# A fused attention layer on eight cores: own and odd sums in one run of columns, K scaled on ScalarE, low rank in two blocks, root transposed, order redrawn

## The chip, the cores and the metric

The kernel runs on the eight cores of one Trainium2 chip. The sixteen batches of the input are dealt out two to a core, and the cores exchange nothing. The metric is the device time of the slowest core in microseconds (us). Before the change the median of three runs is 148.67 us (148.65 to 149.37).

## The reference

Two blocks follow each other for each batch of 128 time steps and 512 channels. The first is an RWKV block with 32 heads of 16 channels, the second an attention over instance-normed channels.

```python
xa  = ln(x);  sx = previous(xa) - xa                      # previous time step, the state ahead of the first
xxx = tanh((xa + sx * maa_x) @ maa_w1).reshape(b, l, 5, 32)   # the low rank: five parts of 32
xm  = xa + sx * (maa_stack + einsum(xxx, maa_w2))         # five mixes: k, w, v, r, g
w   = exp(-exp(time_decay + tanh(xw @ td_w1) @ td_w2))
r, k, v = xr @ Wr.T, xk @ Wk.T, xv @ Wv.T;  g = silu(xg @ Wg.T)
for t: a = k_t v_t;  out_t = r_t (u * a + s);  s = a + w_t * s       # for each head, 16 x 16
x1  = x + groupnorm(out) * g @ Wo.T
x2  = x1 + sigmoid(xr2 @ Wfr.T) * (relu(xk2 @ Wfk.T) ** 2 @ Wfv.T)   # xk2, xr2: mixes of ln(x1)
A   = softmax((Wn inorm(x2) + bn) (Wm inorm(ctx) + bm));  out = Wo (Wl ctx + bl) A + bo + x2
```

## The kernel before

Each core holds both of its batches, 0 and 1, in SBUF; all data is float32. Channels lie on the partitions in four chunks of 128, and the 128 time steps are stored as 64 odd ones followed by 64 even ones. The state is not stepped through 128 times: two steps are taken together, so that a scan runs over 64 pairs.

The program is five lists of instructions, one for each engine, written as small generators ("streams") for one batch and one stage. A string for each engine (`ORDER_PE`, `ORDER_ACT`, `ORDER_DVE`, `ORDER_POOL`, `ORDER_SP`, L53 to L76) says which stream issues its next piece: `a0:4` is four pieces of stage a of batch 0. Engines take their list strictly in that order and wait for each other by semaphores. The stages that matter here are:

- `a`: layer norm, turning x to channels on partitions, the low rank and the five mixes, in the order v, k, w, r, g. VectorE makes the input `M0` of the low rank in four chunks, TensorE multiplies it with `W1` (L883) into parts of 96, 96 and 32 rows, ScalarE takes the tanh (L455, L459, L461) into `XX`, TensorE makes the mixes in pairs (v and k, then w and r, then g; L899), and VectorE does two passes over each (the one multiplies in PSUM, the other adds into `MX`; both are recorded at L595). The eighth such pass of a batch gives the mix r.
- `v`, `kr`, `g`, `w`: the projections (L870, through `out_chunk`) and the decay. The k projection waits for the mix r, as it writes to the PSUM bank that the mix r used. `KT` is K after ScalarE has copied it out of PSUM (L492).
- `vb`: V of batch 0 spread over partitions by TensorE (L935) and copied out by ScalarE (L472) and VectorE (L673).
- `s`: the state. For each of four chunks of each batch GpSimd (POOL) multiplies K and V for the odd and the even steps (L379, L392), the two are added (by VectorE for batch 0, by POOL at L397 for batch 1), VectorE scans (L708) and multiplies with R, and TensorE sums over the heads (L987).
- `own`: the part of `out` that comes from the same step (u times r times k) and the part of the even step that comes from the odd one. VectorE makes the products `RQ` in stream `q`: 128 columns of r times k, then 64 columns of r times the other step's k. TensorE sums each over a head's channels: the first with `HEADU`, a 0/1 matrix whose rows ScalarE has multiplied with u (L435), the second with the plain 0/1 matrix `HEAD`.
- `e`: the group norm's variance and its inverse root. The root comes out with time on the partitions and is turned by a matmul with the identity (L1003).
- `c` and `l`: output projection, second norm and feed-forward, then the attention. TensorE makes the scores (L1089), ScalarE the exponentials (L579), VectorE the maxima (L830) and the division (L838), TensorE turns the result (L858), ScalarE copies that out (L584), and TensorE multiplies it with the values (L870 with `GL`).

All loads are issued by SyncE in one fixed order: x, small vectors, W1, W2, the V weights, the decay weights, the K weights and the rest. A few dozen matmuls of the identity (`warm`, L1050) are issued early on TensorE.

Of the kernel before, what the change touches and what calls it, by code (L numbers as in the profile page):

```python
# [6 lines left out]
P = 128  # L7
BATCHES, L, E = 16, 128, 512
NB = BATCHES // CORES
C4 = E // P  # L10
H, S = 32, 16
# [46 lines left out]
)  # L58
ORDER_ACT = (
# [4 lines left out]
)  # L64
ORDER_DVE = (
# [5 lines left out]
)  # L71
ORDER_POOL = (
    "k:7 a0:1 a1:1 k:1 a1:1 a0:1 k:3 s0:4 f1:1 s0:5 f0:1 s0:1 s1:3 k:2 s1:11 c0:2 c1:2 l0:1 l1:1 "
)
ORDER_SP = (
    "load:14 v1:5 load:4 out0:2 out1:2 out0:1 out1:1 "  # L76
# [25 lines left out]
def rwkv_attention_kernel(nc, x, ctx, w8, w1, w2, td1, td2, wl1, vecs, st01, s0, u, out):  # L102
    with ExitStack() as es:
# [11 lines left out]
        W1 = sb("W1", [P, C4, 2 * P + DM])  # L115
# [14 lines left out]
        HEADU = sb("HEADU", [P, C4, P])  # L130
# [295 lines left out]
        def act_program(ac):  # L426
            w = Waits(ac)

            def stream_k():
# [3 lines left out]
                w.wait_ge(d_su, 32)  # L433
                for m in range(C4):
                    ac.activation(HEADU[:, m], flat(HEAD[:]), ACT.Copy, scale=U[:, m:m + 1]).then_inc(a_k, 1)  # L435
# [767 lines left out]
```

## Time and profile before

| what | value |
|---|---|
| median of the runs | 148.67 us |
| the profiled execution itself | 149.76 us |
| its slowest core's span, first to last instruction | 147.3 us |
| spans of the eight cores | 145.6 to 147.3 us |
| TensorE busy (matmuls) on the page | 132.3 us, 90% |
| VectorE busy | 107.4 us, 73% |
| GpSimd (POOL) busy | 64.3 us, 44% |
| ScalarE busy | 48.2 us, 33% |

The profile is of one execution. Its own time lies 2.46 us above the longest span. Views of the trace are of core 6, which had the longest span, where no other core is named; "PE" is TensorE, "PEld" its weight loads, "DVE" VectorE, "ACT" ScalarE, "POOL" GpSimd. Start times count from the first instruction of a core. A float32 matmul or weight load that the program issues once stands as two instructions in the trace, a turn (transpose) as one.

### The profile page before, as it was taken

To read this page: it belongs to the slowest core of one execution; us is meant where nothing else is said; L and a number is where in the kernel's file an instruction comes from. 1 tells how busy PE (TensorE), PEld (TensorE's weight loads), DVE (VectorE), ACT (ScalarE), POOL (GpSimd) and SP (SyncE) were. 2 spreads that over 40 slices of the span, in tenths; PEclk is the share of its full clock that TensorE was granted. 3 is DMA by queue.
4 is the path that set the end of the run, shared out by engine and by line. 5 is a ranking of instruction groups with operands and counts; after the bars stand their busy time and mean duration, and the time that the engine had idled before them with its cause. 6 is when DMAs were issued, how large, how long until landed. Compare 5 with 4: busy or idle time off the path is not lost.

```text
span 146.8 us, 2196 instructions; the slowest of 8 cores (145.6 to 147.3 us)
## 1 busy us (share of the span) xinstructions
PE 132.3 (90%) x848; PEld 96.6 (66%) x848; DVE 107.4 (73%) x192; ACT 48.2 (33%) x117; POOL 64.3 (44%) x64
## 2 busy tenths in 40 slices
PE   5969999999999999999845985989999999689992
PEld 5959998699999797955731323287445744256881
DVE  0578705966999999999999999995259502978631
ACT  0064210341413223479402044414030053258540
POOL 5450000007999999999999997000020200200000
PEclk9999999999999999999955599999999999999999
DMA  5899999200000599700298000000000000000112
GB/s 104 203 243 305 309 304 309 84 0 0 2 4 16 159 195 304 259 3 2 29 246 267 35 0 0 0 0 0 0 4 0 0 0 0 2 0 0 36 36 71
DMA packets 7280, 12.96 MB, mean 88 GB/s; under 512 B 867, under 2 KB 1635, under 8 KB 7270
## 3 DMA queue, kind: packets, MB, share of 16 engines
q1 hardware_dynamic: 7270, 12.82, 30.9%
q8 instruction: 6, 0.10, 0.3%
q14 instruction: 4, 0.03, 0.1%
HBM read 12.04 MB, written 0.79 MB: 87 GB/s over the span
## 4 chain that ended last, share of the span: by engine, by line
PE 45%; POOL 39%; DVE 5%; ACT 3%; DMA 3%; issue 2%; POOLq 1%; SPq 0%; DVEq 0%; ACTq 0%
PE PS L870 16%; POOL BV L379 13%; POOL BV L392 12%; POOL BV L397 6%; PE PS L1033 5%; PE PS L883 4%; PE PS L1089 3%; DMA X<-in_x 3%; PE PS L1041 3%; POOL RS L323 3%; PE PS L858 2%; PE PS L1012 2%; PE PS L899 2%; POOL KE L388 2%; PE PS L935 1%
## 5 line engine op out<-in xcount | busy, mean ns | idle before, releaser
L870 PEld LDWEIGHTS PS<-MX,W 128*128 128x128 f32 x256 | 29.4, 192 | 3.7 <-issue 3.5
L870 PE MATMUL PS<-MX,W 128*128 128x128 f32 x256 | 31.2, 278 | 0.0
L379 POOL TENSOR_TENSOR BV<-KT,VB 128x1008 f32<-128x1008 f32 x8 | 18.7, 2338 | 24.3 <-ACT KT L492 24.3
L392 POOL TENSOR_TENSOR BV<-KE,VB 128x1008 f32<-128x1008 f32 x8 | 19.7, 2458 | 0.1
L708 DVE TENSOR_TENSOR_SCAN BV<-PS,BV 128x512 f32<-128x512 f32 x16 | 18.6, 1206 | 0.2 <-POOL BV L397 0.2
L595 DVE TENSOR_TENSOR BV<-BV,PS 128x2048 f32<-128x2048 f32 x8 | 18.2, 2281 | 0.1
L320 POOL TENSOR_SCALAR RS<-MV 128x1 f32<-128x1 f32 x8 | 2.0, 248 | 37.2 <-DVE MV L603 37.1
L524 ACT ACTIVATE PS<-WP 128x512 f32<-128x512 f32 x8 | 4.8, 600 | 17.3 <-DVE BV L708 14.2
L595 DVE TENSOR_TENSOR PS<-PS,SX 128x512 f32<-128x512 f32 x10 | 6.9, 690 | 4.0 <-PE PS L899 4.0
L1050 PE MATMUL PS<-ID 128*128 128x128 f32 x48 | 8.2, 336 | 1.5 <-POOL HALF L336 1.5
L397 POOL TENSOR_TENSOR BV<-BV 128x1008 f32<-128x1008 f32 x4 | 9.3, 2335 | 0.3
L987 PE MATMUL PS<-BV,HEAD 128*32 128x512 f32 x64 | 9.4, 662 | 0.0
L830 DVE TENSOR_REDUCE SM<-PS 128x1 f32<-128x512 f32 x8 | 5.5, 681 | 4.6 <-PE PS L1089 4.6
L1050 PEld LDWEIGHTS PS<-ID 128*128 128x128 f32 x48 | 7.6, 248 | 1.6 <-POOL HALF L336 1.5
L870 PEld LDWEIGHTS PS<-VT,W 128*128 128x128 f32 x64 | 7.4, 192 | 1.1 <-DVE VT L598 1.1
L870 PE MATMUL PS<-VT,W 128*128 128x128 f32 x64 | 7.8, 278 | 0.3 <-DVE VT L598 0.3
L579 ACT ACTIVATE VB<-PS,SM 128x512 f32<-128x512 f32 x8 | 5.5, 687 | 7.3 <-DVE SM L830 7.3
L1012 PE MATMUL PS<-W,OT 128*128 128x512 f32 x16 | 7.8, 623 | 0.0
L1089 PE MATMUL PS<-MM,GB 128*128 128x512 f32 x16 | 7.6, 599 | 0.0
L601 DVE BATCH_NORM_STATS2 BST<-X 128x6 f32<-128x512 f32 x6 | 4.1, 691 | 4.7 <-DMA X<-in_x 4.6
L1033 PE MATMUL PS<-W,KT 128*128 128x512 f32 x16 | 7.5, 592 | 0.0
L870 PE MATMUL PS<-MX,GL 128*128 128x256 f32 x32 | 7.4, 379 | 0.0
(136 smaller groups left out, 229.1 us busy)
## 6 DMA issues: line engine op xcount, KB each, us to landing
W<-in_w SPq DMA_DIRECT2D x8, 1024.0 KB, 11.0
VB<-scr_v SPq DMA_DIRECT2D x4, 256.0 KB, 4.7
W<-in_w SPq DMA_DIRECT2D x1, 576.0 KB, 7.2
X<-in_x SPq DMA_DIRECT2D x2, 256.0 KB, 3.7
CT<-in_ctx SPq DMA_DIRECT2D x2, 256.0 KB, 13.5
out<-M SPq DMA_DIRECT2D x4, 128.0 KB, 1.7
WL<-in_wl SPq DMA_DIRECT2D x1, 256.0 KB, 12.5
scr_v<-VT SPq DMA_DIRECT2D x1, 256.0 KB, 2.0
```

The lines of the kernel that those rows point to most:

```text
L379: po.tensor_tensor(vo, KT[:, b, m, 0:N2 - 1].unsqueeze(1).to_broadcast([P, S, N2 - 1]), VB[:, b, :, 0:N2 - 1], ALU.mult).then_inc(g_s[b], 1)
L392: po.tensor_tensor(ve, KE[:, b, m, 0:N2 - 1].unsqueeze(1).to_broadcast([P, S, N2 - 1]), VB[:, b, :, N2:L - 1], ALU.mult).then_inc(g_s[b], 1)
L397: po.tensor_tensor(vo, vo, ve, ALU.add).then_inc(g_s[b], 1)
L595: return dv.tensor_tensor(o, a, b, op)
L708: sc = dv.tensor_tensor_scan(s_, PS[:, BANK_DECAY, :], b_, 0.0, ALU.mult, ALU.add)
L870: mm = pe.matmul(o, l, r, start=i == 0, stop=i == len(pairs) - 1)
L883: mm = pe.matmul(PS[0:size, bank, at:at + L], W1[:, ec, part * P:part * P + size], M0[:, b, ec], start=ec == 0, stop=ec == C4 - 1)
L987: mm = pe.matmul(PS[H * g:H * g + H, BANK_SUM, :], HEAD[:, 0], BV[:, (C4 * b + m) % NBV, :, 4 * g:4 * g + 4].rearrange("p s j n -> p j s n ...
L1012: mm = pe.matmul(PS[:, M, :], OT[:, b, m], W[:, W_O % 4, m, :], start=m == 0, stop=m == C4 - 1)
L1033: mm = pe.matmul(PS[:, F, :], M2[:, b, ec], W[:, W_FR % 4, ec, :], start=ec == 0, stop=ec == C4 - 1)
L1050: mm = pe.matmul(PS[:, BANK_DECAY, 0:P], ID[:], ID[:], start=True, stop=True)
L1089: pe.matmul(PS[:, score_bank(b, tc), :], flat(MN[:, b])[:, tc * P:(tc + 1) * P], MM[:, b], start=True, stop=True).then_inc(p_sco[b], 1)
```

## The change

Five edits are made together.

1. **Low rank in two blocks.** The fifth part of the low rank (32 rows) no longer has a block of its own: its columns stand in a gap of the second block, between the two parts that were there. `W1` has 256 columns in place of 288. TensorE issues eight matmuls for a batch in place of twelve. ScalarE takes the three tanh of the second block one by one, where it took two of them in one instruction. The V projection, and the mix g, wait for the fifth tanh where they waited for the fourth.
2. **K scaled by u on ScalarE.** `HEADU` is gone. Right after `KT`, ScalarE writes u times K into `RQ` in four instructions of 128 columns for each batch; VectorE then multiplies R with that in place.
3. **Own and odd sums in one run.** Both parts of `RQ` are now summed with the same `HEAD`, in one matmul of 192 columns for each chunk: four for a batch in place of eight.
4. **Root transposed.** The root is turned by a transpose in place of a matmul with the identity.
5. **Order redrawn.** All five strings change in places.

```diff
-        W1 = sb("W1", [P, C4, 2 * P + DM])
+        W1 = sb("W1", [P, C4, 2 * P])
...
-                low = PS[:, BANK_P[b], 0:2 * L].rearrange("p (f t) -> p f t", t=L)
-                ac.activation(XX[0:DM, b, 1:3], low[0:DM], ACT.Tanh).then_inc(a_xx[b], 1)
-                yield
-                ac.activation(XX[64:64 + DM, b, 1], low[64:64 + DM, 0], ACT.Tanh).then_inc(a_xx[b], 1)
-                yield
+                for at, to, f in ((0, 0, 1), (64, 64, 1), (DM, 0, 2)):
+                    ac.activation(XX[to:to + DM, b, f], PS[at:at + DM, BANK_P[b], 0:L], ACT.Tanh).then_inc(a_xx[b], 1)
+                    yield
...
+                w.wait_ge(d_su, 32)
+                w.wait_ge(a_kt[b], 1)
+                for m in range(C4):
+                    ac.activation(RQ[:, b, m, 0:L], KT[:, b, m], ACT.Copy, scale=U[:, m:m + 1]).then_inc(a_kt[b], 1)
+                    yield
...
-                tt(RQ[:, b, :, 0:L], R, KT[:, b], ALU.mult).then_inc(v_rq[b], 1)
+                tt(RQ[:, b, :, 0:L], R, RQ[:, b, :, 0:L], ALU.mult).then_inc(v_rq[b], 1)
...
-                for part in range(3):
-                    size = DM if part == 2 else 64 + DM
-                    bank, at = (BANK_P[b], (part - 1) * L) if part else (BANK_M[b], 0)
+                for part in range(2):
+                    size = 64 + DM
+                    bank = (BANK_M, BANK_P)[part][b]
...
             def stream_v(b):
-                w.wait_ge(a_xx[b], 4)
+                w.wait_ge(a_xx[b], 5)
...
-                out_chunk(PS[:, BANK_M[b], 0:L], [(HEADU[:, m], RQ[:, b, m, 0:L]) for m in range(C4)])
-                out_chunk(PS[:, BANK_M[b], L:L + N2], [(flat(HEAD[:]), RQ[:, b, m, L:L + N2]) for m in range(C4)]).then_inc(
+                out_chunk(PS[:, BANK_M[b], 0:L + N2], [(flat(HEAD[:]), RQ[:, b, m]) for m in range(C4)]).then_inc(
...
-                pe.matmul(PS[:, BANK_M[b], 3 * H:3 * H + L], ROOT[:, b], ID[:], start=True, stop=True).then_inc(p_var[b], 1)
+                pe.transpose(PS[:, BANK_M[b], 3 * H:3 * H + L], ROOT[:, b], ID[:]).then_inc(p_var[b], 1)
...
-    "warm:5 a0:1 warm:1 a1:1 warm:1 a0:4 warm:1 a1:1 v0:4 a1:1 v0:1 a1:1 a0:1 a1:1 vb:1 w0:1 vb:1 w0:1 kr0:4 a0:1 "
+    "warm:5 a0:1 warm:1 a1:1 warm:1 a0:3 warm:1 a1:1 v0:4 a1:1 v0:1 a0:1 a1:1 vb:1 w0:1 vb:1 w0:1 kr0:4 a0:1 a1:1 "
```

What the strings move is read best from the lists of instructions. The first place is TensorE, from the first low-rank matmul to the second round of mixes. `PS<-M0,W1` is the low rank, `PS<-XX,W2` the mixes, `PS<-MX,W` the V projection of batch 0 and `PS<-VT,SAME` its mean. Before:

```order
L883 MATMUL PS<-M0,W1 96x128 x8
L883 MATMUL PS<-M0,W1 32x128 x4
L899 MATMUL PS<-XX,W2 128x128 x8
L1050 MATMUL PS<-ID 128x128 x3
L883 MATMUL PS<-M0,W1 96x128 x4
L870 MATMUL PS<-MX,W 128x128 x16
L883 MATMUL PS<-M0,W1 96x128 x4
L870 MATMUL PS<-VT,SAME 128x128 x4
L883 MATMUL PS<-M0,W1 32x128 x4
L899 MATMUL PS<-XX,W2 128x128 x16
```

and after:

```order
L881 MATMUL PS<-M0,W1 96x128 x8
L897 MATMUL PS<-XX,W2 128x128 x8
L1047 MATMUL PS<-ID 128x128 x3
L881 MATMUL PS<-M0,W1 96x128 x4
L868 MATMUL PS<-MX,W 128x128 x16
L881 MATMUL PS<-M0,W1 96x128 x4
L868 MATMUL PS<-VT,SAME 128x128 x4
L897 MATMUL PS<-XX,W2 128x128 x16
```

The two groups of 32 rows are gone, one ahead of the first mixes and one ahead of the second; all else stands in the same order.

The second place is VectorE at the same time: the chunks of `M0` of batch 1, and the two passes over the first mix of batch 0. Before:

```order
L595 TENSOR_TENSOR SX<-EXT 128x4x64 x2
L598 SCALAR_TENSOR_TENSOR M0<-SX,VEC,EXT 128x128 x4
L595 TENSOR_TENSOR PS<-PS,SX 128x512
L595 TENSOR_TENSOR MX<-PS,EXT 128x512
```

and after:

```order
L593 TENSOR_TENSOR SX<-EXT 128x4x64 x2
L596 SCALAR_TENSOR_TENSOR M0<-SX,VEC,EXT 128x128 x3
L593 TENSOR_TENSOR PS<-PS,SX 128x512
L596 SCALAR_TENSOR_TENSOR M0<-SX,VEC,EXT 128x128
L593 TENSOR_TENSOR MX<-PS,EXT 128x512
```

The fourth chunk of batch 1 has moved between the two passes over the first mix.

The third place is TensorE near the end, in stage `l`: `PS<-ID,VB` are the turns, `PS<-MM,GB` the scores, `PS<-MX,GL` the products with the values. Before, the last products of batch 0 and the turns around them read:

```order
L858 MATMUL PS<-ID,VB 128x128 x8
L1089 MATMUL PS<-MM,GB 128x512 x3
L858 MATMUL PS<-ID,VB 128x128 x4
L1089 MATMUL PS<-MM,GB 128x512
L858 MATMUL PS<-ID,VB 128x128 x4
L870 MATMUL PS<-MX,GL 128x256 x4
```

and after:

```order
L856 MATMUL PS<-ID,VB 128x128 x8
L1086 MATMUL PS<-MM,GB 128x512 x2
L856 MATMUL PS<-ID,VB 128x128 x4
L1086 MATMUL PS<-MM,GB 128x512 x2
L856 MATMUL PS<-ID,VB 128x128 x8
L868 MATMUL PS<-MX,GL 128x256 x4
```

Four turns of batch 1 have moved ahead of the first products of batch 0; the amount of work is the same.

## Rows read from the trace of the kernel before

**Rows 1.** Spans and granted clock, the slowest core.
```profile
core 6: 147.3 us, clock 0.965
```

**Rows 2.** Timeline: first V projection, core 4, then core 6 (start, us, engine, line, operation).
```profile
16.49 0.68 PE L870 MATMUL PS<-MX,W 128*128 128x128 f32 x4 [0.69 <-DMA W<-in_w]
...
16.27 0.91 PE L870 MATMUL PS<-MX,W 128*128 128x128 f32 x6
```

**Rows 3.** Timeline: last VectorE instruction, core 4, then core 6.
```profile
144.05 0.48 DVE L598 SCALAR_TENSOR_TENSOR M<-PS,WOB,X 128x256 f32<-128x256 f32 x1 [1.24 <-PE PS L870]
...
143.83 0.48 DVE L598 SCALAR_TENSOR_TENSOR M<-PS,WOB,X 128x256 f32<-128x256 f32 x1 [1.24 <-PE PS L870]
```

**Rows 4.** Timeline of SyncE: V weights' load issued on core 6; its landing.
```profile
3.86 0.41 SPq L247 DMA_DIRECT2D W<-in_w  x1
...
DMA to landing us min/median/max: 11.1/11.1/11.1
```

**Rows 5.** The chain that ended last, in time: start us, us, what.
```profile
21.92 0.99 PE PS L883 x8
...
32.73 0.61 ACT KT L492
...
33.51 2.33 POOL BV L379
...
99.71 0.22 PE PS L1003 x2
```

**Rows 6.** Windows: stretch, us, busy PE, PEld, DVE, ACT, POOL (instructions), clock, DMA, GB/s.
```profile
33.40:60.00 26.60, 26.60 (x235) 24.03 (x234) 25.77 (x28) 7.11 (x20) 25.95 (x17) 1.00 0.40 110
...
71.00:85.00 14.00, 10.41 (x38) 5.84 (x37) 13.86 (x26) 1.86 (x7) 13.84 (x7) 0.63 0.51 151
...
91.00:105.00 14.00, 13.16 (x77) 8.05 (x78) 9.62 (x27) 4.10 (x10) 0.00 (x0) 1.00 0.00 0
```

**Rows 7.** Timeline from the tanh of the first block to the K projection.
```profile
12.36 0.27 ACT L455 ACTIVATE XX<-PS 32x128 f32<-32x128 f32 x1
...
13.17 1.14 DVE L598 SCALAR_TENSOR_TENSOR M<-SX,VEC,EXT 128x128 f32<-128x128 f32 x4
13.49 1.16 PE L899 MATMUL PS<-XX,W 33*128 33x128 f32 x16
...
14.70 0.70 DVE L595 TENSOR_TENSOR PS<-PS,SX 128x512 f32<-128x512 f32 x1 [0.39 <-PE PS L899]
...
15.43 0.69 DVE L595 TENSOR_TENSOR MX<-PS,EXT 128x512 f32<-128x512 f32 x1
...
24.05 0.70 DVE L595 TENSOR_TENSOR PS<-PS,SX 128x512 f32<-128x512 f32 x1 [1.40 <-PE PS L899]
...
27.97 0.69 DVE L595 TENSOR_TENSOR MX<-PS,EXT 128x512 f32<-128x512 f32 x1
...
28.95 3.74 PE L870 MATMUL PS<-MX,W 128*128 128x128 f32 x32
```

**Rows 8.** Timeline of ScalarE around the scalings that go and come.
```profile
36.55 0.60 ACT L524 ACTIVATE PS<-WP 128x512 f32<-128x512 f32 x1 [3.11 <-POOL WP L385]
...
37.09 1.26 ACT L435 ACTIVATE HEADU<-HEAD,U 128x128 f32<-128x128 f32 x4
...
59.94 0.60 ACT L497 ACTIVATE GT<-PS 128x512 f32<-128x512 f32 x1 [2.27 <-PE PS L870]
```

**Rows 9.** Timeline of TensorE's weight loads: 64-column sums of `own`, batch 0.
```profile
51.29 0.97 PEld L870 LDWEIGHTS PS<-RQ,HEAD 128*128 128x128 f32 x8
```

**Rows 10.** Timeline: POOL's product during VectorE's second add.
```profile
48.55 3.29 POOL L392 TENSOR_TENSOR BV<-KE,VB 128x1008 f32<-128x1008 f32 x1
```

**Rows 11.** Timeline of the end: output of batch 0, last division, last turns.
```profile
136.90 0.48 DVE L598 SCALAR_TENSOR_TENSOR M<-PS,WOB,X 128x256 f32<-128x256 f32 x1 [1.05 <-PE PS L870]
...
139.03 0.49 DVE L838 TENSOR_SCALAR VB<-VB,SM 128x512 f32<-128x512 f32 x1
139.09 1.01 PEld L858 LDWEIGHTS PS<-ID,VB 128*128 128x128 f32 x8
```

More of the change, by code:

```diff
@@ L53 @@
 ORDER_PE = (
[4 rows of a table removed]
[4 rows of a table added]
 )
 ORDER_ACT = (
[4 rows of a table removed]
[4 rows of a table added]
 )
 ORDER_DVE = (
[5 rows of a table removed]
[5 rows of a table added]
 )
 ORDER_POOL = (
-    "k:7 a0:1 a1:1 k:1 a1:1 a0:1 k:3 s0:4 f1:1 s0:5 f0:1 s0:1 s1:3 k:2 s1:11 c0:2 c1:2 l0:1 l1:1 "
+    "k:6 a0:1 a1:1 k:2 a1:1 a0:1 k:3 s0:4 f1:1 s0:5 f0:1 s0:1 s1:3 k:2 s1:11 c0:2 c1:2 l0:1 l1:1 "
 )
 ORDER_SP = (
-    "load:14 v1:5 load:4 out0:2 out1:2 out0:1 out1:1 "
+    "load:14 v1:5 load:4 out0:2 out1:3 out0:1 "
 )
@@ L129, in rwkv_attention_kernel @@
         HALF = sb("HALF", [P, 1])
-        HEADU = sb("HEADU", [P, C4, P])
         ONE_ROW = sb("ONE_ROW", [1, P])
@@ L432, in stream_k @@
                 yield
-                w.wait_ge(d_su, 32)
-                for m in range(C4):
-                    ac.activation(HEADU[:, m], flat(HEAD[:]), ACT.Copy, scale=U[:, m:m + 1]).then_inc(a_k, 1)
-                yield
             def norm(b, i, dst, src, ready, need, done):
@@ L684, in stream_q @@
                 w.wait_ge(p_r[b], 1)
-                w.wait_ge(a_kt[b], 1)
+                w.wait_ge(a_kt[b], 1 + C4)
                 w.wait_ge(a_w[b], 3)
-                tt(RQ[:, b, :, 0:L], R, KT[:, b], ALU.mult).then_inc(v_rq[b], 1)
+                tt(RQ[:, b, :, 0:L], R, RQ[:, b, :, 0:L], ALU.mult).then_inc(v_rq[b], 1)
                 yield
@@ L877, in stream_a @@
                 w.wait_ge(d_w1, 16)
-                for part in range(3):
-                    size = DM if part == 2 else 64 + DM
-                    bank, at = (BANK_P[b], (part - 1) * L) if part else (BANK_M[b], 0)
+                for part in range(2):
+                    size = 64 + DM
+                    bank = (BANK_M, BANK_P)[part][b]
                     for ec in range(C4):
                         w.wait_ge(v_m0[b], ec + 3)
-                        mm = pe.matmul(PS[0:size, bank, at:at + L], W1[:, ec, part * P:part * P + size], M0[:, b, ec],
+                        mm = pe.matmul(PS[0:size, bank, 0:L], W1[:, ec, part * P:part * P + size], M0[:, b, ec],
                                        start=ec == 0, stop=ec == C4 - 1)
-                    if part != 1:
-                        mm.then_inc(p_low[b], 1)
+                    mm.then_inc(p_low[b], 1)
                     yield
@@ L916, in stream_v @@
             def stream_v(b):
-                w.wait_ge(a_xx[b], 4)
+                w.wait_ge(a_xx[b], 5)
                 yield from project(b, "v", p_v[b])
@@ L964, in stream_own @@
                 w.wait_ge(v_rq[b], 2)
-                w.wait_ge(a_k, 1 + C4)
+                w.wait_ge(g_k, 10)
                 w.wait_ge(v_ma[b], 2 * NF)
-                out_chunk(PS[:, BANK_M[b], 0:L], [(HEADU[:, m], RQ[:, b, m, 0:L]) for m in range(C4)])
-                out_chunk(PS[:, BANK_M[b], L:L + N2], [(flat(HEAD[:]), RQ[:, b, m, L:L + N2]) for m in range(C4)]).then_inc(
+                out_chunk(PS[:, BANK_M[b], 0:L + N2], [(flat(HEAD[:]), RQ[:, b, m]) for m in range(C4)]).then_inc(
                     p_own[b], 1)
@@ L1152, in layout @@
     w1 = p0("maa_w1").reshape(C4, P, NF, DM).transpose(1, 0, 2, 3)[:, :, mixes]
-    w1_ = np.zeros((P, C4, 2 * P + DM), w1.dtype)
+    w1_ = np.zeros((P, C4, 2 * P), w1.dtype)
     w2_ = np.zeros((P, 3, E), w1.dtype)
@@ L1156, in layout @@
         at = 64 * (f % 2)
-        w1_[:, :, f // 2 * P + at:f // 2 * P + at + DM] = w1[:, :, f]
+        col = P + DM if f == 4 else f // 2 * P + at
+        w1_[:, :, col:col + DM] = w1[:, :, f]
         w2_[at:at + DM, f // 2] = p0("maa_w2")[mixes[f]]
```

1 line of the change is left out of this document (removed), and 24 rows, old and new, of tables (ORDER_ACT, ORDER_DVE, ORDER_PE).

## The prediction

> **What bounds the kernel now.** I read four views in this order: the spans, the chain that ended last, the busy time by window, and the timeline of the stretches that the chain goes through.
>
> The spans say which core counts: core 6, 147.3 us [rows 1]. The timeline shows something simpler than a list of limits. From the first V projection to the last VectorE instruction core 6 takes 143.83 - 16.27 = 127.56 us, and core 4 takes 144.05 - 16.49 = 127.56 us [rows 2, 3]. So what follows the V projection is one rigid body, and a core is late or early by what came ahead of it. On core 4 that is the load of the V weights, for which TensorE stood 0.69 us; on core 6 the weights landed at 3.86 + 11.1 = 14.96 us, 1.3 us before they were used, and the arithmetic decided [rows 2, 4].
>
> The chain says what the rigid body is made of. Up to 32.73 us it is TensorE's work, the last piece being the K projection; ScalarE copies K, and at 33.51 us POOL begins its products [rows 5]. From there POOL and VectorE are both full: 25.95 and 25.77 of 26.60 us, later 13.84 and 13.86 of 14.00 us [rows 6]. POOL has a fixed amount to do, so this middle (to about 91 us) moves with the moment K is ready, and nothing TensorE saves inside it counts: there TensorE is busy for only 10.41 of 14 us between 71 and 85. After 91 us TensorE leads again, busy for 13.16 of 14 us [rows 6]. A cut is therefore worth something ahead of 33 us or behind 91 us.
>
> **Low rank, batch 0: 0.2 to 0.45 us.** The third block goes. Eight instructions of its kind took 0.99 us [rows 5], and the first mixes, at 13.49 us, stood right behind it. Without it they wait for the second tanh, which ends at 12.36 + 0.27 = 12.63 us, so they can start at about 12.70, 0.8 us earlier. But VectorE limits what comes of that. Its first pass came 1.21 us after the mixes began (14.70 - 13.49), so it could come at 13.91; it now stands behind three chunks of M0, which end at 13.17 + 3/4 x 1.14 = 14.03. It ends at 14.73, the moved fourth chunk (1.14/4 = 0.29) fits behind it, and the second pass begins at 14.98 in place of 15.43 [rows 7]. The V projection is ready 0.45 us earlier. It also waits for a fifth tanh; ScalarE does three of 0.27 us from 12.7 us on, done before 13.7, so that costs nothing. A core that waits for the weights gains only what the load gains: W1 is 64 KB shorter out of about 2.5 MB queued up to the end of the V weights, which took from 0.73 to 14.96 us, so at most 0.36 us and at least nothing; I take 0.2. For the slowest core of an execution, which can be of either kind, I take 0.3 us.
>
> **Low rank, batch 1: 0.9 us.** The same 0.99 us go ahead of the second mixes [rows 5]. VectorE waited 1.40 us for these (at 24.05) and then ran without a gap to the mix r, which ends at 27.97 + 0.69 = 28.66; the K projection starts at 28.95 [rows 7]. With the wait shortened all of this moves up by up to 0.99. What is late next is the spread of V over partitions, which hands its banks from VectorE and ScalarE back to TensorE in the middle of this stretch; I leave 0.1 us for it and take 0.9, bounds 0.7 and 0.99.
>
> **Root: 0.11 us.** For batch 1 it is on the chain with 0.22 us in two instructions [rows 5]; a turn is one. Bounds 0 and 0.22. For batch 0 it lies in the middle, where it is hidden.
>
> **Own and odd sums: nothing.** Eight instructions of 64 columns took 0.97 us [rows 9]. A run of 192 columns costs at least one such group and at most both, so TensorE saves 0 to 0.97 us a batch, between 50 and 76 us, where POOL and VectorE set the pace.
>
> **K scaled on ScalarE: nothing.** Four scalings took 1.26 us for `HEADU`; now there are four for each batch. For batch 0 they stand ahead of a copy that had waited 3.11 us for POOL, for batch 1 ahead of a tanh that had waited 2.27 us for TensorE [rows 8]. POOL's products need `KT`, not the scaled K, so nobody on the chain waits for them. With that cover gone each batch would cost 1.26 us.
>
> **The order at the end: a loss of 0.3 us.** Four turns of batch 1 now come ahead of the first products of batch 0. Eight turns take 1.01 us, so these products, and the output that VectorE makes of them at 136.90 us, come about 0.45 us later. Queued behind that output on VectorE are the last maximum of batch 1, its exponential on ScalarE and the last division, which ends at 139.03 + 0.49 = 139.52; the last four turns need it, and TensorE reaches them at 139.09 + 1.01/2 = 139.6 [rows 11]. The slack is 0.1 us and the delay 0.45, so about 0.3 us reach the end. Bounds 0 (if the earlier exponentials give it back) and 0.5.
>
> The other moves (POOL's rstd ahead of one select, a gate of batch 1 behind a product, a norm's statistics by one place) change neither engine's total and stand where POOL and VectorE are both full: 0, with a bound of 0.2 either way.
>
> **Sum.** 0.3 + 0.9 + 0.11 - 0.3 = 1.0 us. Core by core it is 0.45 + 0.9 + 0.11 - 0.3 = 1.16 on core 6 and 0.2 + 0.9 + 0.11 - 0.3 = 0.91 on core 4, 1.03 in the mean. The profiled execution took 149.76 us (span 147.3 and 2.46 around it) and would take 148.73; the median of 148.67 us would become 147.64, or 147.6 us, 0.7% less. 0.5%, or 0.74 us, is about what a measurement of this kernel can tell from no change.
>
> **Rivals.**
>
> *The middle does not follow.* POOL and VectorE disturb each other: POOL's product took 3.29 us while VectorE added two tiles of SBUF, against 2.33 for the same shape undisturbed [rows 5, 10], a loss of 0.96 us for one meeting. VectorE's adds are started by POOL's own results, so the meetings should come along with the shift; but VectorE's list changes ahead of them, and one meeting more would take back 0.96 of the 1.0 us. Together with a slowest core held by its load the time would be 148.5 us. Against it: no instruction of POOL or VectorE in the middle is longer or fewer.
>
> The Trainium skill ("SBUF — State Buffer", section "Who interferes with whom") says that a VectorE instruction with two SBUF inputs and a GpSimd instruction that reads SBUF exclude each other, and that the one issued first makes the other wait. By that rule the new in-place product adds no meeting, since one of its inputs is in PSUM; the 3.29 us agree with the rule.
>
> *More than I count.* If the end costs nothing and both blocks count in full, the gain is 0.99 + 0.99 + 0.11 = 2.1 us and the time 146.6 us. For it: the mixes were next to the block on TensorE. Against it: VectorE's row at 13.17 us.
>
> *Slower: TensorE's clock.* Between 71 and 85 us the granted clock is 0.63 on average, that is, partly at 1.2 in place of 2.4 GHz, in a stretch where TensorE is idle for 3.6 of 14 us; from 91 us on it is 1.00 [rows 6]. The new kernel gives TensorE less to do just there (up to 0.97 us a batch). Should the lower level last beyond 91 us, each microsecond of work on the chain takes two: 3.5 us of it would give 148.67 - 1.0 + 3.5 = 151.2 us, and it decides once more than 1.0 us of work falls under it. Against it: the long runs from 85 us on are unchanged.
>
> The Trainium skill ("TensorE: Matmul & The Clock Gate", section "What's actually happening") calls the slow clock the default and says that activity releases it. By that rule taking matmuls away can only lengthen the slow part; the 0.63 agrees, but it falls where TensorE isn't the limit.
>
> **How the numbers follow.** The forecast, 147.6 us (its own range 147.1 to 148.1), has 0.65; the middle that does not follow, 148.5 us, 0.20; the larger gain, 146.6 us, 0.08; the clock, 151.2 us, 0.07. The range of 146.8 to 148.4 us leaves out about two in ten: the clock, the larger gain's far half and the upper part of the second case. Faster by over 0.5% means below 147.93: most of the first case (0.57), the larger gain (0.08) and a little of the second, 0.67. Slower by over 0.5% is the clock, 0.07. The rest, 0.26, is the same.
>
> **What would show it.** Right: the low rank has eight float32 matmuls a batch; the V projection starts near 15.8 us on a core whose weights are early, the K copy near 31.4, POOL's first product near 32.2; from there to POOL's last product the distance is unchanged; the clock from 91 us on is 1.00; the output of batch 0 comes nearer to the end by about 0.4 us. Wrong: a K copy less than 0.9 us earlier; a distance from POOL's first product to the last VectorE instruction that grows by more than 0.4 us; a V projection that begins with a wait for its load on most cores; a fall of the clock behind 91 us.

## The result, and the profile after

The changed kernel takes 147.13 us (147.09 to 147.34, 4 runs) against 148.74 us for the kernel before measured beside it (148.65 to 149.37, 4 runs). The ratio is 0.9886, 95% interval 0.9857 to 0.9915: 1.61 us or 1.1% faster. The forecast was 147.6 us, a gain of 1.07. Single executions of a kernel can be some per cent longer, with a lower granted clock on some cores; the times given here leave these out.

The profiled execution took 147.34 us. Its slowest core is core 3 (before: core 6 [rows 1]):

```profile
core 3: 145.5 us, clock 0.965
```

The page's first part (busy time, share of the span, instructions) and the clock of its second part, on that core:

```profile
PE 130.0 (89%) x814; PEld 94.1 (65%) x814; DVE 107.1 (74%) x192; ACT 49.7 (34%) x123; POOL 64.1 (44%) x64
PEclk9999999999999999999755799999999999999999
```

TensorE is busy for 130.0 us where it was 132.3, ScalarE for 49.7 where it was 48.2. The busy sums changed by two microseconds and say nothing of where these were on the path. That is read from four instructions that every core has: the first V projection, POOL's first product, the second norm's activation that makes `XN` for batch 0, and the projection near the end that the scores of batch 1 are made from ("score input", L1078; L1081 before); the last VectorE instruction closes the last stretch. On core 3 after the change (start, us, engine, line, operation; the bracket is the wait ahead of it):

```profile
16.05 0.80 PE L868 MATMUL PS<-MX,W 128*128 128x128 f32 x5 [0.83 <-DMA W<-in_w]
...
32.40 2.34 POOL L378 TENSOR_TENSOR BV<-KT,VB 128x1008 f32<-128x1008 f32 x1 [23.55 <-ACT KT L485]
...
89.47 0.81 ACT L435 ACTIVATE XN<-X,NM,RS 128x512 f32<-128x512 f32 x1 [0.47 <-POOL NM L325]
...
127.42 1.12 PE L1078 MATMUL PS<-OT,WL 128*128 128x512 f32 x2 [1.75 <-DVE OT L605]
...
142.93 0.48 DVE L596 SCALAR_TENSOR_TENSOR M<-PS,WOB,X 128x256 f32<-128x256 f32 x1 [1.24 <-PE PS L868]
```

The differences of neighbours, 16.35, 57.07, 37.95 and 15.51 us, come out the same within 0.05 us on all eight cores, so they are a sharp measure. In the profiled execution of the kernel before one core is late in the second of them (57.37 us where the other seven have 57.06 to 57.13); the table's 57.08 is the middle of the eight.

| stretch (middle of the cores, us) | before | after | difference | predicted |
|---|---|---|---|---|
| first V projection to POOL's first product | 17.24 | 16.35 | -0.89 | -0.9 (low rank, batch 1) |
| to `XN` of batch 0 | 57.08 | 57.08 | 0 | 0 |
| to the score input of batch 1 | 38.06 | 37.95 | -0.11 | -0.11 (root) |
| to the last VectorE instruction | 15.18 | 15.50 | +0.32 | +0.3 (order at the end) |
| all four: the rigid body | 127.56 | 126.88 | -0.68 | -0.71 |
| start of the first V projection, mean | 16.18 | 15.36 | -0.82 | |
| the same, latest of the eight | 16.59 | 16.05 | -0.54 | -0.3 |

The body gives 0.68 of the 1.61 us, as forecast. POOL's first product begins at 31.7 us in the mean of the cores and at 32.40 on the slowest; 32.2 was forecast. The other 0.9 us lie outside the body. A part of the start is as rigid as the body: from the first low-rank matmul to VectorE's second pass over the first mix it is 4.89 us before and 4.31 after, in the middle of the cores, and the same in every other trace of the two kernels, so 0.58 us belong to the edit. And from the last VectorE instruction to the end of the program it is 2.69 us before and 2.63 after; SyncE's last two waits, for the outputs of the two batches, stand in the other order now. The two kernels below that keep its old order have 2.69 on most cores, all others 2.63. That makes 1.32 us; the last 0.3 us are in no stretch that repeats.

The core with the longest span of the kernel before, core 6, wasn't late by what came ahead of the body, as the prediction took it. Its V projection began earlier than core 5's (16.27 and 16.59 us). It was last because 3.48 us passed from its last VectorE instruction to the end of the program, while its last output landed [rows 1, 3]; on the other seven cores these were 2.68 to 2.78.

### The profile page after: what moved, and what is told of

It reads as the page before. It is cut to its first block, busy times and chain, and to the rows that moved or that the text cites. A ratio compares the mean times of both kernels' runs of the same rounds, so it can differ in the third digit from the quotient of the medians.

```text
span 145.5 us, 2135 instructions; the slowest of 8 cores (144.3 to 145.5 us)
## 1 busy us (share of the span) xinstructions
PE 130.0 (89%) x814; PEld 94.1 (65%) x814; DVE 107.1 (74%) x192; ACT 49.7 (34%) x123; POOL 64.1 (44%) x64
## 4 chain that ended last, share of the span: by engine, by line
PE 29%; POOL 23%; DVE 5%; ACT 2%; issue 1%; POOLq 1%; DVEq 0%
PE PS L868 9%; POOL BV L391 8%; POOL BV L396 6%; POOL BV L378 6%; PE PS L1030 5%; PE PS L1086 3%; PE PS L1038 3%; PE PS L1009 2%; PE PS L856 2%; PE PS L984 1%; PE PS L1078 1%; POOL KE L387 1%; PE PS L863 1%; DVE VT L596 1%; PE PS L996 1%
## 5 line engine op out<-in xcount | busy, mean ns | idle before, releaser
L1038 PE MATMUL PS<-W,WT 128*128 128x512 f32 x16 | 7.4, 592 | 0.0
```

Source lines behind the costliest of these rows:

```text
L1038: mm = pe.matmul(PS[:, M, :], KK[:, b, f], W[:, W_FV % 4, f, :], start=f == 0, stop=f == C4 - 1)
```

## The experiments

Two theories stood at first. By the one the five terms of the sum are separate and each edit can be taken out with its term. By the other the start is set by loads that wander, and then neither the time nor the start says much about one edit. Later runs turned to a third question: what hides TensorE in the middle.

### The old order at the end

The changed kernel with the old order of `l1` on two engines:

```diff
-    ... l0:2 l1:2 l0:1 l1:2 l0:1 l1:1 l0:1 l1:1 l0:1 l1:4 "      # TensorE
+    ... l0:2 l1:3 l0:1 l1:1 l0:2 l1:2 l0:1 l1:4 "
-    "l0:1 l1:2 l0:1 l1:5 "                                        # ScalarE
+    "l0:1 l1:1 l0:1 l1:6 "
```

> The new kernel with the end of the order strings of TensorE and ScalarE put back (the four turns of batch 1 behind the first products of batch 0 again). If the redrawn end costs what the prediction's term says, the distance from the first score input of batch 1 (L1078) to the last VectorE instruction goes back from 15.50 to 15.18 us, and the time is 0.3 us below the new kernel's 147.13, near 146.8 us. Rival: the planner's order is as good or better as a whole (the earlier exponentials pay it back elsewhere); then the distance changes, but the time stays at 147.1 or rises.

The last stretch is 15.18 us again on every core, the other three stay (but for one core, which is late by 0.45 us in the second), and the body is 126.56 us: the 0.32 us belong to this order. After the change TensorE waits at its last turns for the division of batch 1 (VectorE's division, then the turns' weight loads, then the last output, core 3):

```profile
138.23 0.49 DVE L836 TENSOR_SCALAR VB<-VB,SM 128x512 f32<-128x512 f32 x1
...
138.77 0.42 PEld L856 LDWEIGHTS PS<-ID,VB 128*128 128x128 f32 x4 [0.34 <-DVE VB L836]
...
142.93 0.48 DVE L596 SCALAR_TENSOR_TENSOR M<-PS,WOB,X 128x256 f32<-128x256 f32 x1 [1.24 <-PE PS L868]
```

With the old order it goes from one turn to the next without a wait, core 3 again:

```profile
136.70 0.49 DVE L836 TENSOR_SCALAR VB<-VB,SM 128x512 f32<-128x512 f32 x1
136.76 1.01 PEld L856 LDWEIGHTS PS<-ID,VB 128*128 128x128 f32 x8
...
141.51 0.48 DVE L596 SCALAR_TENSOR_TENSOR M<-PS,WOB,X 128x256 f32<-128x256 f32 x1 [1.24 <-PE PS L868]
```

The time shows nothing of this: 147.20 us (ratio 0.9855, 0.9807 to 0.9902), in another set of runs than the 147.13 us. A third of a microsecond is less than what the start does from one execution to the next.

### W1 with its 32 unused columns again

```diff
-        W1 = sb("W1", [P, C4, 2 * P])
+        W1 = sb("W1", [P, C4, 2 * P + DM])      # loaded, the last 32 columns are not used
```

> The new kernel, but W1 is loaded with its old 288 columns, 32 of them unused, so that 64 KB more are queued ahead of the V weights. If the shorter W1 is what brought the V weights earlier (they landed at 14.8 us in the mean of the cores, 15.5 before), they land 0.2 to 0.7 us later, the first V projection moves by as much on cores that wait, and the time rises by 0.2 to 0.6 us to 147.3 to 147.7. Rival: landings wander from execution to execution by as much anyway and the 64 KB don't matter; then the mean landing stays within 0.2 us of 14.8 and the time within 0.1 us of 147.13.

The V weights land at 15.86 us in the mean of the cores, 14.82 in the changed kernel; six cores instead of one wait for them, and the time is 147.71 us (ratio 0.9904, 0.9864 to 0.9943). This is what the load theory expects, but alone it proves little: three executions with the same 288 columns (the kernel before twice, and the one with everything but the low rank, below) had 15.54, 15.41 and 15.14, and seven others with the changed kernel's 256 had 14.47 to 15.31. The wander is about as large as the effect. The body is 126.88 us.

### The low rank alone, and everything but the low rank

The first is the kernel before with two blocks of the low rank and the two moves of its pieces; VectorE keeps its old order. The second is the kernel before with the other edits and its three blocks.

```diff
-                for part in range(3):                          # first of the two, on the kernel before
-                    size = DM if part == 2 else 64 + DM
+                for part in range(2):
+                    size = 64 + DM
...
-        HEADU = sb("HEADU", [P, C4, P])                        # second of the two, on the kernel before
...
-                tt(RQ[:, b, :, 0:L], R, KT[:, b], ALU.mult).then_inc(v_rq[b], 1)
+                tt(RQ[:, b, :, 0:L], R, RQ[:, b, :, 0:L], ALU.mult).then_inc(v_rq[b], 1)
...
-                pe.matmul(PS[:, BANK_M[b], 3 * H:3 * H + L], ROOT[:, b], ID[:], start=True, stop=True).then_inc(p_var[b], 1)
+                pe.transpose(PS[:, BANK_M[b], 3 * H:3 * H + L], ROOT[:, b], ID[:]).then_inc(p_var[b], 1)
```

> The kernel before with the low rank in two blocks alone (the order strings changed only where the third block stood). By the terms of the prediction this is nearly the whole gain: 0.9 us between the V projection and POOL's first product (16.35 us in place of 17.24), 0.3 to 0.8 us ahead of it, nothing lost at the end; the time is 1.2 to 1.7 us below the kernel before, about 147.0 to 147.5, at or a little below the new kernel. Rival: the gain needs the redrawn order of VectorE at the start; then the V projection comes no earlier than before (16.2 us in the mean) and the gain is 0.9 us at most, 147.8 us.

> The kernel before with the other edits alone: K scaled by u on ScalarE, own and odd sums in runs of 192 columns, root transposed; low rank in three blocks and the old order. If these are hidden, as the prediction has it, only the root of batch 1 shows: 0.1 us less than before, 148.6 us, that is within what can be measured of no change; POOL's first product to the norm's application (L440 in the kernel before) stays 57.1 us. Rival: TensorE does bound the middle, and 2 x 0.5 us of own sums come out of the time: 147.7 us.

| kernel | V projection to POOL | to `XN` | to the score input | to the end | ratio |
|---|---|---|---|---|---|
| low rank alone | 16.25 | 57.08 | 38.06 | 15.18 | 0.9887 (0.9849 to 0.9925) |
| the rest alone | 17.24 | 57.06 | 37.95 | 15.18 | 0.9927 (0.9899 to 0.9955) |

In the body the edits come apart cleanly: the first stretch moves with the low rank alone (by 0.99 us, the whole block), the third with the root alone. The low rank without the changed VectorE order gains 0.99 us behind the V projection, with it 0.89; ahead of it, from the first low-rank matmul to VectorE's second pass, it takes 4.42 us against 4.31 with the new order. Ahead of the V projection VectorE's order differs by the moved fourth chunk of `M0` alone, and this gains 0.11 us. The 0.10 us behind it come from another move in VectorE's list: the small reduction of the state (`S0M`). Core 6 with the old order, then with the new one; the passes over the second round of mixes begin at the same time on both:

```profile
22.16 0.70 DVE L593 TENSOR_TENSOR PS<-PS,SX 128x512 f32<-128x512 f32 x1 [0.42 <-PE PS L897]
22.77 0.28 DVE L629 TENSOR_REDUCE S0M<-S 128x8 f32<-128x128 f32 x1
22.96 0.68 DVE L593 TENSOR_TENSOR MX<-PS,EXT 128x512 f32<-128x512 f32 x1
23.56 0.69 DVE L593 TENSOR_TENSOR PS<-PS,SX 128x512 f32<-128x512 f32 x1
```

```profile
22.16 0.70 DVE L593 TENSOR_TENSOR PS<-PS,SX 128x512 f32<-128x512 f32 x1 [0.41 <-PE PS L897]
22.89 0.69 DVE L593 TENSOR_TENSOR MX<-PS,EXT 128x512 f32<-128x512 f32 x1
23.50 0.28 DVE L629 TENSOR_REDUCE S0M<-S 128x8 f32<-128x128 f32 x1
23.70 0.69 DVE L593 TENSOR_TENSOR PS<-PS,SX 128x512 f32<-128x512 f32 x1
```

With the reduction between the two passes over one mix, the next mix's first pass begins at 23.56 us; with the reduction behind them, at 23.70. By the body the rest alone should be 0.1% faster, and 0.7% was measured. That miss is taken up below.

### Own and odd sums twice, on two chips

```diff
+                out_chunk(PS[:, BANK_M[b], 0:L + N2], [(flat(HEAD[:]), RQ[:, b, m]) for m in range(C4)])
                 out_chunk(PS[:, BANK_M[b], 0:L + N2], [(flat(HEAD[:]), RQ[:, b, m]) for m in range(C4)]).then_inc(
```

> The changed kernel with the own and odd sums of each batch issued twice into the same place (the second pass overwrites the first): four more matmuls of 192 columns for each batch, somewhere near 1.0 to 1.5 us more on TensorE a batch. Theory (the middle belongs to POOL and VectorE, TensorE's work there is hidden): from POOL's first product to the second norm (XN) 57.08 us as before, body 126.88. Rival (a sum on TensorE in the middle counts): this distance longer by 0.5 to 2 us. Second rival (more work on TensorE lifts the granted clock between 71 and 85 us and thereby shortens something): the distance shorter, the clock there above 0.75.

> The changed kernel once more, beside the next one. Theory (the body from the first V projection to the last VectorE instruction is rigid, the start wanders with the loads): body 126.88 us to a hundredth or two on every core, in the profile; the first V projection of the slowest core anywhere from 15.8 to 16.8 us; time 147.0 to 147.6 us. Rival (the 147.13 us of the first measurement is the kernel's own, repeatable to 0.1 us): 147.1 us again with the slowest V projection at 16.0.

In the set of runs to which these two belong even the plain copy of the changed kernel was slower, 148.51 us (148.23 to 148.73), and its body longer: 128.3 to 128.8 us on cores 0 to 3, 127.3 to 127.5 on 4 to 7, all of it between POOL's first product and `XN` (58.5 to 59.0 and 57.4 to 57.7 instead of 57.08). Both expectations for the copy missed. The windows say why; core 0 of the copy, then core 0 of the changed kernel in its first profile (columns as in [rows 6]):

```profile
58.00:72.00 14.00, 13.39 (x82) 9.17 (x81) 12.49 (x16) 8.73 (x25) 13.84 (x10) 0.82 0.13 36
...
58.00:72.00 14.00, 12.92 (x94) 9.46 (x93) 13.81 (x21) 9.43 (x25) 13.84 (x10) 1.00 0.21 64
```

The granted clock is 0.82 instead of 1.00, and VectorE, busy for 13.81 us, now is for 12.49. It waits, and for TensorE; VectorE on core 0 of the copy:

```profile
69.04 0.69 DVE L593 TENSOR_TENSOR OT<-GT,PS 128x512 f32<-128x512 f32 x1 [0.59 <-ACT KT L528]
...
71.15 0.20 DVE L741 TENSOR_SCALAR PS<-PS 128x32 int32<-128x32 int32 x1 [0.81 <-PE PS L996]
```

The second wait is for the sums of batch 0's group norm (L996); the first is for ScalarE, which writes the squares of `out` into the tile `KT` for this norm and itself waited 1.17 us for TensorE. Together they are 1.40 us, what the stretch is longer by on this core (58.48 - 57.08). On all cores the clock falls to 0.81 at about 58 us; on cores 0 to 3 that lasts to about 73 us, on 4 to 7 to about 64, and these lose less. The Trainium skill ("TensorE: Matmul & The Clock Gate", section "Seeing it yourself") names a peak-current limit that holds a whole die at 13/16 of the full clock; the 0.81 of the rows is that share (0.8125), and the four cores of a die have it together. Here it ended under load: on core 4 TensorE was busy for 6.00 of the 6 us before 64 us and for 6.39 of the 7 us behind. Besides the three traces of this set (the third is of the last version below) no other shows it, and whether it goes with the chip isn't known: the record gives the number 0 to the chip of this set and to that of the four kernels above, whose traces have 1.00 in the stretch.

With the sums twice, in the same set of runs, the stretch is 58.75 to 59.05 us on cores 4 to 7, core by core 1.2 to 1.6 us more than in the copy, and 59.8 to 60.9 on cores 0 to 3, 0.8 to 2.4 more. So most of the added work counted here. What this says of a clock of 1.00 was open, so the kernel ran again on another chip:

> The kernel e7_own2 again, the own and odd sums of each batch issued twice: 1.30 us more on TensorE ahead of the group norm's sums of batch 0 (the rows of the changed kernel show 1.30 us for one group, 1.74 us for the old two). In the changed kernel TensorE ends those sums 0.49 us before VectorE takes them up (70.01 against 70.50 on core 3), at a granted clock of 1.00. Theory (this slack of half a microsecond is all that hides TensorE in the middle): where the clock is 1.00 from 58 to 72 us, VectorE waits about 0.8 us there and the distance from POOL's first product to XN grows from 57.08 to about 57.9; where the clock is 0.81 in that stretch, the slack is gone from the start and it grows by the whole 1.3 us, from 58.5 to 59.8. Rival (TensorE in the middle is hidden whatever it does): 57.08.

There the clock was 1.00 from 58 to 72 us on all eight cores. Five cores had 57.74 to 57.82 us, the expected 57.9 and not the rival's 57.08. VectorE on core 0:

```profile
59.78 0.69 DVE L596 SCALAR_TENSOR_TENSOR GT<-GT,PS 128x512 f32<-128x512 f32 x1 [0.57 <-ACT GT L495]
...
70.85 0.20 DVE L741 TENSOR_SCALAR PS<-PS 128x32 int32<-128x32 int32 x1 [0.22 <-PE PS L997]
```

Here are two waits that the changed kernel doesn't have, 0.79 us together: for the g projection by way of ScalarE, and for the group norm's sums. They delay VectorE by 0.83 us, of which 0.67 arrive at `XN`. The other three cores had 58.9 to 59.1 us. On them TensorE was at 0.50 of its clock (1.2 GHz) from about 79 to 86 us, its output projection took 5.66 us without a pause, and VectorE waited for it a third time, on core 2:

```profile
87.86 0.69 DVE L593 TENSOR_TENSOR X<-X,PS 128x512 f32<-128x512 f32 x1 [1.09 <-PE PS L1010]
```

### Own and odd sums in two groups again, and the kernel before once more

```diff
-                out_chunk(PS[:, BANK_M[b], 0:L + N2], [(flat(HEAD[:]), RQ[:, b, m]) for m in range(C4)]).then_inc(
+                out_chunk(PS[:, BANK_M[b], 0:L], [(flat(HEAD[:]), RQ[:, b, m, 0:L]) for m in range(C4)])
+                out_chunk(PS[:, BANK_M[b], L:L + N2], [(flat(HEAD[:]), RQ[:, b, m, L:L + N2]) for m in range(C4)]).then_inc(
```

> The changed kernel with the own and odd sums in two groups again (128 and 64 columns, both with the plain matrix): 0.44 us more on TensorE a batch, which is just what this edit removes. Theory (a slack of 0.49 us covers it): at a granted clock of 1.00 from 58 to 72 us the distance from POOL's first product to XN stays 57.08 with the slack down to about 0.05; at 0.81 it is longer than in the changed kernel by 0.44 to 0.55 us (about 59.0 on the cores that had 58.5). Rival (the edit is worth its 0.44 us everywhere): 57.5 at a clock of 1.00. Rival (worth nothing anywhere): no difference at 0.81 either.

> The kernel before once more, to have its trace on the chip of these runs. Theory: from the first V projection to POOL's first product 17.24 us, from there to XN 57.08 where the clock is 1.00 in the middle and about 0.5 us more than the changed kernel where it is 0.81 from 58 to 72 us; then 38.06 and 15.18. Rival (the low clock costs both kernels the same): no difference in the middle at 0.81.

Neither met the 0.81. The two groups give 57.04 to 57.08 us on seven cores and 57.21 on one, the kernel before 57.06 to 57.10 on seven and 57.41 on one. Each of the late cores has one wait more than the others: VectorE waits 0.19 and 0.33 us for the output projection. So at full clock this edit is worth nothing, as predicted, and the slack is why. The sums of TensorE and the VectorE instruction that takes them up, core 3, kernel before (this run), then after:

```profile
70.45 1.08 PE L999 MATMUL PS<-SAME,KT 128*128 128x32 f32 x8
...
71.57 0.20 DVE L743 TENSOR_SCALAR PS<-PS 128x32 int32<-128x32 int32 x1
```

```profile
68.93 1.08 PE L996 MATMUL PS<-SAME,KT 128*128 128x32 f32 x8
...
70.50 0.19 DVE L741 TENSOR_SCALAR PS<-PS 128x32 int32<-128x32 int32 x1
```

Before, the sums end at 71.53 and are taken up at 71.57: 0.04 us to spare. After, they end at 70.01 and are taken up at 70.50: 0.49 us. What the edit took off TensorE in batch 0 (0.44 us: a group of 1.30 us for two of 1.74) is now slack. It should pay where TensorE is slowed. The kernel before has no trace at 0.81, but the spans of its runs beside the copy are on record: 148.30 us in the mean of cores 0 to 3 and 147.37 of cores 4 to 7, against 146.55 and 146.45 beside the four kernels above, that is 1.75 and 0.92 us more. The changed kernel's cores are longer there by 1.23 and 0.47 than in its first runs. So the kernel before loses about 0.5 us more, and 0.44 us of work at 0.81 would be 0.54. This agrees with the ratio of 0.9804 (0.9752 to 0.9855) of the copy; a trace of the kernel before is missing.

It isn't why the rest alone measured 0.7%. Its runs and those of the kernel before beside it have a mean granted clock of 0.980 and 0.978 over the cores, where the kernel before has 0.958 in the runs with 0.81. In the median the slowest core's span is 146.6 against 147.5 us, the mean of all cores 146.07 against 146.50: most of it is how far one core of the kernel before falls behind the others. What holds that core back in those runs stays open.

### K scaled twice

```diff
                 for m in range(C4):
+                    ac.activation(KU[:, b, m], KT[:, b, m], ACT.Copy, scale=U[:, m:m + 1])     # a tile that nobody reads
                     ac.activation(RQ[:, b, m, 0:L], KT[:, b, m], ACT.Copy, scale=U[:, m:m + 1]).then_inc(a_kt[b], 1)
```

> The changed kernel with each of the four scalings of K by u issued once more for each batch, into a tile of its own that nobody reads: four more ScalarE instructions a batch, about 1.26 us at the rate of the four scalings of the kernel before. Theory (the 3.11 us and 2.27 us that ScalarE waited behind them cover them twice): POOL's first product to XN 57.08 us where the clock is 1.00 from 58 to 72 us, body 126.88. Rival (a cover of about half a microsecond, as on TensorE, is all there is): the distance longer by 0.3 to 0.8 us, with a wait of VectorE or POOL for ScalarE in the middle that the changed kernel doesn't have.

57.04 to 57.10 us on all cores, body 126.88: four more scalings a batch cost nothing. The cover is smaller than expected, though. For batch 1 the changed kernel's ScalarE, and then this one's, core 3:

```profile
58.35 0.60 ACT L495 ACTIVATE GT<-PS 128x512 f32<-128x512 f32 x1 [0.48 <-PE PS L868]
...
60.36 0.70 ACT L501 ACTIVATE GB<-GT,HV 128x128 f32<-128x128 f32 x2 [0.92 <-DVE GT L596]
```

```profile
57.72 0.58 ACT L497 ACTIVATE GT<-PS 128x512 f32<-128x512 f32 x1
...
59.11 0.70 ACT L503 ACTIVATE GB<-GT,HV 128x128 f32<-128x128 f32 x2 [0.33 <-DVE GT L598]
```

The wait of 2.27 us behind the scalings [rows 8] had become two of 0.48 and 0.92 by the change itself, and a second set of scalings leaves 0.33 of them.

### A version that is faster than both

The changed kernel with the old order at the end, and with W1 packed without gaps:

```diff
-        W1 = sb("W1", [P, C4, 2 * P])
+        W1 = sb("W1", [P, C4, 2 * (64 + DM)])
...
-                        mm = pe.matmul(PS[0:size, bank, 0:L], W1[:, ec, part * P:part * P + size], M0[:, b, ec],
+                        mm = pe.matmul(PS[0:size, bank, 0:L], W1[:, ec, part * size:part * size + size], M0[:, b, ec],
```

> The changed kernel with the old order at the end on TensorE and ScalarE, and W1 packed without gaps: 192 columns instead of 256, 128 KB less ahead of the V weights. Theory (the slowest core is held by the load of the V weights, and the bytes ahead of them count): at the 231 GB/s that core 3 shows between 8 and 12 us, 128 KB are 0.57 us; V weights landing in the mean at 14.3 us instead of 14.8, the slowest V projection about 0.4 us earlier than in the copy of the changed kernel beside it, body 126.57 us (0.31 shorter), so about 0.7 us less time than that copy, near 146.5 us. Rival A (the landing wanders from one execution to the next whatever is loaded): landing anywhere from 14.3 to 15.5, the time only 0.3 us below the copy. Rival B (the end order gives nothing in the time): the body 0.31 shorter, the time equal to the copy's.

> The kernel e6_best again (old order at the end, W1 of 192 columns). Theory: the V weights land in the mean near 14.0 us as they did, against 14.7 to 14.8 in the two traces of the changed kernel; slowest V projection 15.4 to 15.6; body 126.57 us at a clock of 1.00 in the middle, where the time is about 146.6 us and the ratio to the kernel before 0.983 to 0.987; with 0.81 in the middle near 148.2 us and 0.978. Rival (the early landing of the first run was chance): landing 14.8 or later and a time no better than 146.9 us at full clock.

Beside the copy of the changed kernel, in the runs with 0.81: 148.18 us against 148.51, V weights landing at 14.03 us in the mean against 14.72, the slowest V projection at 15.48 against 15.86. The landing came as expected; of the 0.7 us expected in the time 0.33 arrived, no more than the old order at the end gives alone. In a later set of runs: 146.73 us (146.37 to 146.88), ratio to the kernel before 0.9811 (0.9759 to 0.9864), body 126.54 us, landing at 14.44 us where two runs with the changed kernel's W1 had 15.19 and 15.31 on that chip. The load of the V weights on core 6, issued at 3.87 and 3.86 us, from issue to landing, in the changed kernel's first profile, then in this last run:

```profile
DMA to landing us min/median/max: 10.6/10.6/10.6
```

```profile
DMA to landing us min/median/max: 10.1/10.1/10.1
```

By the columns of W1 that are loaded, 288, 256 and 192, the landing is at 15.48 us (mean of four executions, 15.14 to 15.84), 14.95 (eight, 14.47 to 15.31) and 14.23 (two, 14.03 and 14.44). It falls in the order of the bytes, which supports an effect; its size isn't settled by so few, on several chips. It moves the start only on cores that wait for the load, none of eight and one of eight with the packed W1.

Not every late start is a load. The two latest first V projections of all, 17.61 us on one core of the low rank alone and 17.25 on one of the two groups of sums, waited for no load: TensorE was at 0.50 of its clock from about 11.5 to 15 us there, and the way from the low rank to the second pass took 5.45 and 5.63 us instead of 4.41 and 4.31. On the first of these cores TensorE had stood 2.41 us for the input of the low rank just before.

## Why the prediction was right, and where a step was off

**The sum.** 1.07 us were forecast and 1.61 measured. The body is as forecast. The stretches that repeat give 1.32 us: besides the body's 0.68 there are 0.58 of batch 0's low rank, where 0.3 was taken, and 0.06 at the very end, for which it has no term. The rest, 0.3 us, no run ties to an edit; as far as is known it is luck.

**Low rank, batch 1: right.** 0.89 us for 0.9. The 0.1 us that was left for the spread of V turned up, but for another reason: the moved reduction of the state. The low rank alone gained the whole 0.99.

**Root: right.** 0.11 us, and the rest alone has it too.

**Order at the end: right in size and cause, off in one sign to look for.** 0.32 us for 0.3, with the wait of the last turns for the last division. The prediction also said that the output of batch 0 would come nearer to the end by 0.4 us. It came nearer by 0.1 only: 6.83 us before the last instruction (136.10 on core 3) where it was 6.93 [rows 3, 11]. The sentence forgot that the end moves along with the output; its own terms, 0.45 and 0.3 us, would have given 0.15.

**Low rank, batch 0: the step that was mis-sized.** The prediction had 0.45 us where arithmetic decides, 0.2 where loads do, and took 0.3. Core 3 after, then the kernel before (its second execution): the low rank, the mixes, VectorE's passes over the first mix with the moved chunk between them.

```profile
10.08 2.03 PE L881 MATMUL PS<-M,W 128*96 128x128 f32 x16 [0.40 <-DVE M L596]
...
12.32 1.16 PE L897 MATMUL PS<-XX,W 33*128 33x128 f32 x16 [0.21 <-ACT XX L450]
...
13.52 0.70 DVE L593 TENSOR_TENSOR PS<-PS,SX 128x512 f32<-128x512 f32 x1
...
14.12 0.34 DVE L596 SCALAR_TENSOR_TENSOR M<-SX,VEC,EXT 128x128 f32<-128x128 f32 x1
...
14.38 0.68 DVE L593 TENSOR_TENSOR MX<-PS,EXT 128x512 f32<-128x512 f32 x1
```

```profile
10.22 2.98 PE L883 MATMUL PS<-M,W 128*96 128x128 f32 x24 [0.79 <-DVE M L598]
...
13.13 1.16 PE L899 MATMUL PS<-XX,W 33*128 33x128 f32 x16
...
14.34 0.70 DVE L595 TENSOR_TENSOR PS<-PS,SX 128x512 f32<-128x512 f32 x1 [0.39 <-PE PS L899]
...
15.07 0.69 DVE L595 TENSOR_TENSOR MX<-PS,EXT 128x512 f32<-128x512 f32 x1
```

From the first low-rank matmul to the first pass it is 13.52 - 10.08 = 3.44 us, before 14.34 - 10.22 = 4.12: 0.68 us less, and 0.67 were forecast. The next pass comes 0.86 us later instead of 0.73. So the moved chunk costs 0.13 us, where the working had 0.22 (0.67 - 0.45). Over the cores the way to the second pass is 4.31 us against 4.89, 0.58 where 0.45 was forecast. The V weights landed at 14.82 us in the mean against 15.54 in the first two profiles, 0.72 earlier where at most 0.36 were worked out from the bytes, but that counts for little here: of the 0.82 us by which the V projection begins earlier in the mean, 0.58 are the way to the second pass, 0.18 an earlier first low-rank matmul (10.12 us against 10.30) and 0.05 shorter waits for the weights. The 0.18 can be chance: over the traces these means run from 9.95 to 10.30 us with the old loads, in four executions, and from 9.79 to 10.26 with the new, in eight.

**Own and odd sums, K on ScalarE: no cost and no gain, as predicted, with a reason that was too broad.** The text said that nothing TensorE saves between 33 and 91 us counts. At full clock that held: a group of sums in two pieces, or K scaled twice, changed nothing. But the reason is only half true: the kernel before had 0.04 us to spare, the changed one has 0.49, and 1.30 us more on TensorE cost the changed one 0.67 us on five cores and about 2 on three. "POOL and VectorE are full" [rows 6] did not say by how much TensorE was behind being the limit; the waits of VectorE, absent in one kernel and present in the other, did. The 3.6 us in which TensorE is idle between 71 and 85 us [rows 6] don't make up for it, as they lie behind the sums that VectorE takes up at 71.6.

**Rivals.** The middle followed (57.08 twice), and POOL meets VectorE just where it did: the product that begins 15.04 us after POOL's first takes 3.30 us (before 3.29 [rows 10], at the same distance), its neighbours 2.35. VectorE's add of two SBUF tiles, core 3, and POOL's product that begins during it:

```profile
46.52 2.02 DVE L593 TENSOR_TENSOR BV<-BV 128x1008 f32<-128x1008 f32 x1
...
47.44 3.30 POOL L391 TENSOR_TENSOR BV<-KE,VB 128x1008 f32<-128x1008 f32 x1
```

This agrees with the Trainium skill ("SBUF — State Buffer", section "Who interferes with whom"): of a VectorE instruction with two SBUF inputs and a GpSimd one that reads SBUF, the later waits. The clock from 91 us on was 1.00 on every core, so the clock rival did not come, neither here nor in any other trace. But TensorE's clock cost something in another place, as 0.81 from 58 us on in one set of runs. That case was in no rival; it made both kernels slower and the ratio better.

## What to carry to other kernels

Cut a kernel whose cores are rigid behind one instruction at a few instructions that all cores have. Their distances were repeatable to a few hundredths of a microsecond, where whole times in other executions differed by several tenths, and edits came apart that the times could not separate. Before an edit on an engine "that is not the limit" is priced at nothing, read how long its results lie ready before they are taken: 0.49 us and 0.04 us look alike in a table of busy times, and the difference is what a lower clock or the next edit will cost.

## What the runs showed of the hardware

- The same kernel had a granted clock of 0.81 from about 58 us in one set of runs, to about 73 us on four cores and to about 64 on the other four, and 1.00 there in its first profile; its time was 148.51 us instead of 147.13, with the lost time, on the core that was read, in the waits of VectorE for TensorE.
- The fall to half clock between 70 and 87 us begins and ends at another moment on each core of one execution. It costs most cores nothing until TensorE is late: with 1.30 us of added work the three cores on which it ended last, at about 86 us, lost another 1.0 to 1.4 us and five did not. Without the added work VectorE waited for the output projection on one core in each profile of the kernel before, 0.30 and 0.33 us, but not on every core with as late a spell.
- A spell at 0.50 of 3.4 us can also fall into the start: at 11.6 us it made the first low rank and mixes of one core longer by 1.0 us, at 11.5 us in another execution by 1.3.
- The landing of one and the same 1 MB load varied from 13.6 to 16.0 us over the cores of one execution of the changed kernel, and its mean over the cores from 14.5 to 15.3 us over eight executions with the same loads ahead of it.
